# A two-layer expert MLP with a modulated 1x1 convolution: an earlier warm-up, and weight requests that wait for one another

**Trace summary.** The page is one execution under the profiler, slowest core; times in us unless marked ns, Lnnn a source line. Parts: engine busy times, 40 slices in busy tenths (PEclk is TensorE's granted clock), DMA queues, the critical chain, the costliest instruction groups (busy, mean ns, idle before and its releaser), DMA issues.

```text
span 275.4 us, 3870 instructions
## 1 busy us (share of the span) xinstructions
PE 270.1 (98%) x1324; PEld 230.6 (84%) x1324; DVE 180.4 (66%) x381; ACT 118.6 (43%) x221; POOL 21.8 (8%) x63
## 2 busy tenths in 40 slices
PE   7899999999999999999999999999999999999995
PEld 7688888788788888888888888889999888888895
DVE  3695879463698389857468656459888655337374
ACT  3754242222555555353534422256625232475831
POOL 2400000258700000000100000000000000000000
PEclk9999999999999999999999999999999999999999
DMA  6940000004413402240000340000020020000022
GB/s 177 381 171 2 0 1 0 2 0 136 172 14 140 155 0 56 102 155 0 2 2 14 142 155 2 4 2 2 2 79 2 0 79 2 2 0 4 4 76 76
DMA packets 5503, 15.97 MB, mean 58 GB/s; under 512 B 1248, under 2 KB 2016, under 8 KB 4448
## 3 DMA queue, kind: packets, MB, share of 16 engines
q1 hardware_dynamic: 5184, 15.26, 15.6%
q10 hardware_dynamic: 288, 0.26, 0.3%
HBM read 13.42 MB, written 2.10 MB: 56 GB/s over the span
## 4 chain that ended last, share of the span: by engine, by line
PE 95%; DMA 2%; DVE 1%; SPq 0%; ACT 0%; issue 0%; DVEq 0%
PE mlp L750 16%; PE hid L750 16%; PE mlp L752 16%; PE mlp L751 16%; PE hid L751 15%; PE hid L752 15%; DMA w_raw<-in_w1s_dram 2%; PE mlp L786 1%; SPq L270 0%; DVE w_lo L645 0%; ACT w_hi L426 0%; DVE acc L739 0%; PE mlp L797 0%; DVE rows_lo L735 0%; PE hid L797 0%
## 5 line engine op out<-in xcount | busy, mean ns | idle before, releaser
L506 ACT ACTIVATE gelu<-hid,b 128x512 f32<-128x512 f32 x64 | 44.0, 689 | 90.1 <-PE hid L752 90.1
L714 DVE CAST h_hi<-gelu 128x512 fp32r<-128x512 f32 x88 | 37.5, 426 | 64.2 <-ACT gelu L506 63.8
L750 PE MATMUL hid<-x_hi,w_hi 128*128 128x512 f32 (+1 forms) x190 | 72.5, 382 | 0.8 <-DVE w_lo L645 0.8
L751 PE MATMUL hid<-x_lo,w_hi 128*128 128x512 f32 (+1 forms) x190 | 71.9, 378 | 0.0
L752 PE MATMUL hid<-x_hi,w_lo 128*128 128x512 f32 (+1 forms) x190 | 71.8, 378 | 0.0
L752 PE MATMUL mlp<-h_hi,w_lo 128*128 128x512 f32 (+1 forms) x176 | 66.3, 377 | 0.0
L750 PE MATMUL mlp<-h_hi,w_hi 128*128 128x512 f32 (+1 forms) x176 | 66.3, 377 | 0.0
L751 PE MATMUL mlp<-h_lo,w_hi 128*128 128x512 f32 (+1 forms) x176 | 66.3, 377 | 0.0
L716 DVE TENSOR_TENSOR h_lo<-gelu,h_hi 128x512 fp32r<-128x512 f32 x88 | 61.6, 700 | 3.0
L750 PEld LDWEIGHTS hid<-x_hi,w_hi 128*128 128x128 f32 x190 | 35.7, 188 | 7.5 <-DVE w_lo L645 1.2
L752 PEld LDWEIGHTS hid<-x_hi,w_lo 128*128 128x128 f32 x190 | 35.7, 188 | 6.2
(11 more groups left out here) (141 smaller groups left out, 203.8 us busy)
## 6 DMA issues: line engine op xcount, KB each, us to landing
w_raw<-in_w1e_dram SPq DMA_DIRECT2D x4, 1024.0 KB, 4.8
w_raw<-in_w2e_dram SPq DMA_DIRECT2D x4, 1024.0 KB, 4.9
acc<-in_xt_dram SPq DMA_DIRECT2D x3, 512.0 KB, 8.4
out_dram<-acc SPq DMA_DIRECT2D x6, 256.0 KB, 2.1
w_raw<-in_w1s_dram SPq DMA_DIRECT2D x3, 256.0 KB, 6.3
w_raw<-in_w2s_dram SPq DMA_DIRECT2D x1, 768.0 KB, 7.9
acc<-in_xt_dram SPq DMA_DIRECT2D x2, 256.0 KB, 3.3
out_dram<-acc SPq DMA_DIRECT2D x3, 128.0 KB, 2.0
```

The source lines that it names most:

```text
L506: nc.scalar.activation(gelu[:, n % G_RING], hid_bank(n)[:], ACT.Gelu_apprx_tanh, bias=by).then_inc(gelu_ready, 1)
L714: v.tensor_copy(h_hi[:, n % H_RING], gelu[:, n % G_RING]).then_inc(h_hi_ready, 1)
L750: nc.tensor.matmul(to, s_hi, m_hi, start=first, stop=False)
L751: nc.tensor.matmul(to, s_hi, m_lo, start=False, stop=False)
```

**Starting point.**

| what | value |
|---|---|
| median of three runs | 276.24 us |
| the profiled execution's own time | 277.21 us |
| its span | 275.4 us |
| TensorE (PE) busy | 270.1 us (98%) |
| VectorE (DVE) busy | 180.4 us (66%) |
| ScalarE (ACT) busy | 118.6 us (43%) |
| PE in the chain that ended last | 95% |
| PE's waits by what ended them | 1.5 us identity tile, 0.8 us low weights, 0.2 us low rows at the end |

**Reference program.**

```python
for e in range(E):                       # E = 4, two have a weight other than 0
    h = gelu(x @ ew1[e] + eb1[e])        # 256 -> 1024
    out += w_be[:, e] * mask[e] * (h @ ew2[e] + eb2[e])
shared = gelu(x @ sw1 + sb1) @ sw2 + sb2
x = x + out + shared
w = weight * y / 16;  w = w * rsqrt(sum(w * w) + 1e-8)
x = x + einsum('boi,bil->bol', w, x.reshape(b, 256, 1024))
```

**Modification.** The warm-up reads a tile `warm` that VectorE fills with ones, in place of the identity that GpSimd builds, and has 8 products in place of 7; the wait for the identity stands behind it. The request for the small constants moves from the sync engine's queue to ScalarE's. First-layer chunks 3 and 4 are asked for when chunks 1 and 2 have landed, and second-layer blocks 2-7 when blocks 0-1 have. On ScalarE the rounding of the second layer's first chunk stands right behind block 0, and that of first-layer chunks 3 and 4 one block later each.

```diff
--- before.py
+++ after.py
@@ -59,7 +59,7 @@
 LAST_BY_SP, LAST_BY_ACT = LAST[:-1], LAST[-1]
 
 H_RING, HID_RING, G_RING = 4, 4, 3
-WARM_UPS = 7
+WARM_UPS = 8
 LAG = 3
 
 
@@ -149,6 +149,7 @@
         rows_hi = sb("rows_hi", [P, IC, HALF], F32R)
         rows_lo = sb("rows_lo", [P, IC, HALF], F32R)
         ident = sb("ident", [P, P])
+        warm = sb("warm", [P, P])
         table_warm = sb("table_warm", [P, 1])
         ones = sb("ones", [B, P])
 
@@ -168,6 +169,7 @@
         pool_step = sem("pool_step")
         dve_step = sem("dve_step")
         ident_ready = sem("ident_ready")
+        warm_ready = sem("warm_ready")
         consts_ready = sem("consts_ready")
         x_hi_ready = [sem(f"x_hi_ready{g}") for g in range(GROUPS)]
         x_lo_ready = [sem(f"x_lo_ready{g}") for g in range(GROUPS)]
@@ -271,11 +273,13 @@
             for k in (1, 2):
                 a, z = W1_CHUNKS[k]
                 sp.dma_start(w1_raw[:, a:z], w1s[:, a:z]).then_inc(sw1_landed[k], 16)
-            sp.dma_start(sm[:], small).then_inc(small_landed, 16)
             sp.dma_start(w2_raw[:, 0:2], w2s[:, 0:2]).then_inc(sw2_landed[0], 16)
+
             for k in (3, 4):
                 a, z = W1_CHUNKS[k]
+                sp.wait_ge(sw1_landed[k - 2], 16)
                 sp.dma_start(w1_raw[:, a:z], w1s[:, a:z]).then_inc(sw1_landed[k], 16)
+            sp.wait_ge(sw2_landed[0], 16)
             sp.dma_start(w2_raw[:, 2:8], w2s[:, 2:8]).then_inc(sw2_landed[1], 16)
             for g in range(1, GROUPS):
                 sp.dma_start(acc[:, g], xt[:, g]).then_inc(x_landed[g], 16)
@@ -409,6 +413,7 @@
         @block.scalar
         def _(act):
             act.dma_start(w1_raw[:, 0:1], w1s[:, 0:1]).then_inc(sw1_landed[0], 16)
+            act.dma_start(sm[:], small).then_inc(small_landed, 16)
             act.wait_ge(ident_ready, 1)
             nc.scalar.activation(table_warm[:], ident[:, 0:1], ACT.Gelu_apprx_tanh)
 
@@ -486,7 +491,7 @@
             high_x(0)
             high_w1(2)
 
-            after = {(0, 0): [(high_w1, 3), (high_w2, 0)], (0, 1): [(high_w1, 4)], (0, 2): [(high_w2, 1)],
+            after = {(0, 0): [(high_w2, 0)], (0, 1): [(high_w1, 3)], (0, 2): [(high_w1, 4), (high_w2, 1)],
                      (0, 3): [(high_w2, 2)], (0, 4): [(high_x, 1)], (0, 5): [(high_w2, 3)],
                      (1, 0): [(high_x, 2)], (1, 3): [(high_x, 3)],
                      (8, 5): [(copy_rows, 0)], (9, 5): [(copy_rows, 1)], (11, 1): [(keep_last_sums, 0)], (11, 5): [(copy_rows, 2)]}
@@ -681,6 +686,7 @@
                                                   in1=of_block(h_hi[:, n % H_RING], i0, i1), op0=ALU.mult, op1=ALU.subtract)
                 last.then_inc(h_ready, 1)
 
+            v.memset(warm[:], 1.0).then_inc(warm_ready, 1)
             v.memset(run_sum[:], 0.0).then_inc(dve_step, 1)
             chain[0] += 1
             high_w1(0)
@@ -744,7 +750,7 @@
         def _(pe):
             def warm_up(count):
                 for _ in range(count):
-                    nc.tensor.matmul(hid[0][:, 0:P], ident[:], ident[:], start=True, stop=True)
+                    nc.tensor.matmul(hid[0][:, 0:P], warm[:], warm[:], start=True, stop=True)
 
             def product(to, s_hi, s_lo, m_hi, m_lo, first, final):
                 nc.tensor.matmul(to, s_hi, m_hi, start=first, stop=False)
@@ -844,8 +850,9 @@
                      (11, 1): [(turn_last, 0)], (11, 5): [(turn, 2)]}
             EXPERT_LOADS = [(3, j) for j in (2, 3, 4, 5)]
 
+            pe.wait_ge(warm_ready, 1)
+            warm_up(WARM_UPS)
             pe.wait_ge(ident_ready, 1)
-            warm_up(WARM_UPS)
```

**Forecast.** TensorE was taken as the bound, working 270.1 of 275.4 us. Gains of 1.05 us (wait and restart) and 0.2 us (warm-up), less 0.2 us for sharing, gave 276.24 - 1.05 = 275.2 us, between 274.6 and 276.1.

**Effect.** Change in run time: -0.22%.

Over 20 executions each, the changed kernel took 276.15 us in the median (275.80 to 276.37) and the kernel before 276.53 us (275.89 to 277.41): a ratio of 0.9978 with a 95% interval of 0.9970 to 0.9987, that is 0.61 us less (0.36 to 0.83). Not every measure of the gap is as large: the means lie 0.57 us apart, the medians 0.38 us. The two traces differ by more than twice the 0.61 us: the profiled execution took 275.88 us with a span of 274.1 us, against 277.21 and 275.4 us.

A forecast was written before the change was run, and what follows sets the result against it.

The forecast's parts named there:

- the third block's wait: TensorE, between rows at 8.32 and 9.51 us, waits 0.79 us for a weight's low part; removing it gains about 0.95 us.
- slow restart: TensorE's slow restart after that wait at the start of the kernel; avoiding it was to gain 0.1 us.
- The stall as a single wait: At TensorE's start, one 0.79 us wait ended by landing, rounding and subtracting; later chunks have about 0.8 us to spare.
- The chunk's landing: First-layer weight chunk at the start: lands at 6.3 to 7 us instead of about 8.1 us, with three requests moved away.
- The 0.2 us set aside: Remainder taken off the gain for a first-layer chunk that still shares with second-layer weights: 0.2 us.
- The warm-up's 0.2 us: Warm-up starts some 0.45 us sooner; if TensorE's faster pace comes as much sooner, half of that, 0.2 us, is gained.
- The way to a slower end: Chained waits on landings delay later chunks, ScalarE holds up activations, TensorE waits about 1 us more: 277.0 us; slower 0.10.
- the input: At the kernel's start, the first real matmul still waits for the input's landing; no cost was set for it.

**Why the prediction was wrong.**

Forecast were 275.2 us (274.6 to 276.1) and a gain of 1.05 us; measured were 276.15 us and a gain of 0.61 us (0.36 to 0.83). Two terms are used below. The two-block chunk is the 256 KB of weights for the third and fourth first-layer blocks of the first step; ScalarE rounds it, VectorE subtracts, and then TensorE can begin the third block. The third block could start where TensorE, at its pace of 0.23 us a matmul, would have begun it without a wait.

**The main cause of the outcome: TensorE's start-up no longer stalls on weights.** In three traces of the kernel before, TensorE lost 1.06, 0.58 and 0.90 us from the third block on, most of it in waits for split weights; with the change it lost 0.00 us. With the new requests and ScalarE's new order but the old warm-up the kernel gained 0.44 us (ratio 0.9984) and lost nothing in its trace. The new requests alone gained 0.39 us, the new order alone 0.47 us, the new warm-up alone nothing (ratio 1.0005, 0.9992 to 1.0018).

**The step that failed: the stall of one execution was taken for the usual one.** The forecast read the third block's wait in one trace, 0.95 us of delay and 0.1 us of slow restart, and took that 1.05 us from 276.24 us, a median of three executions. The traced execution had taken 277.21 us; only 7 of 66 timed executions of that kernel took as long, and their median is 276.64 us. Two more traces of the unchanged kernel took 276.34 and 276.71 us and lost 0.58 and 0.90 us, so the three traces lose 0.85 us in the mean. The base was off too: the same kernel's 20 executions beside the changed one have a median of 276.53 us, which is 0.29 us of the 0.95 us by which the forecast missed. The warning stood in the table, 0.97 us between the profiled time and the median, and the forecast did not use it. Between the two traced executions themselves the reading closes: 277.21 - 1.06 (the stall) - 0.26 (the third block could start at 8.29 instead of 8.55 us) = 275.89 us, and the traced execution of the changed kernel took 275.88 us. That sum was made afterwards, with the 0.26 us read from the changed kernel's own trace, and only two of that kernel's 20 executions are shorter than 275.88 us.

The forecast also read 6.3 us as the landing time of the two-block chunk. That row is a median over three chunks; this chunk, asked for from about 2.1 us and rounded from 8.10 us, took about 6.0 us. With only ScalarE's order changed the same row reads 6.1 us, though the two-block chunk was rounded from 6.20 us already, so the row does not tell when that chunk lands.

**The stall as a single wait: too simple.** The forecast saw one wait, for the two-block chunk. In the trace with 276.34 us that chunk was early (rounded from 6.60 instead of 8.10 us) and TensorE did not wait for it, but ScalarE, working in order, stood 1.24 us before the next chunk, until 9.05 us, and TensorE paid most of the 0.58 us in pieces at 11.0 and 12.7 us. So an early chunk alone did not free the kernel before of its stall.

**The chunk's landing: right.** 6.3 to 7 us was the estimate; ScalarE began to round it at 6.31 to 6.44 us in the three traces with the new requests. The 0.2 us set aside for a chunk that still shares with other requests was not needed. That sharing is the reason is not shown: with the old requests the chunk was as early in one of five traces (6.20 us).

**The warm-up's 0.2 us: not shown.** TensorE's fast pace did come sooner with the new warm-up, at about 5.3 and 5.9 us in its two traces against 6.0 to 7.2 us in the six with the old one. The third block could start at 8.29 us in both, but with the old warm-up at 8.14 to 8.55 us (four traces with the old requests) and at 8.68 and 8.79 us (two with the new ones), so two traces do not tell a gain of 0.2 us from the spread. Two things held it back: TensorE's first product started 0.1 to 0.2 us later in both traces with the new warm-up (4.83 and 4.84 us against 4.65 to 4.74 us), and the second block then started at 6.80 us, right behind VectorE's subtraction for it that ended at 6.74 us. Alone the warm-up gains nothing; beside the other edits the medians of 276.15 us (with it) and 276.26 us (without) are too near to be told apart.

**The way to a slower end: half of it came, without a loss behind it.** The fear was that the later requests, each waiting for a landing, come late and hold up ScalarE. ScalarE does wait 1.35 us for the large second-layer request, until 13.15 us; TensorE lost nothing by it.

**A price that the forecast put at nothing: the input.** The forecast let the first input land as before. In the three traces with the new requests ScalarE began on the second half of that input 0.80 to 1.13 us after the first half; in the five with the old requests it was 0.67 to 0.78 us. In the trace with 1.13 us TensorE's matmuls on that half stood up to 0.59 us apart instead of 0.43 us, and the third block could start at 8.79 us, the latest of eight traces. What this takes from the gain in the usual execution is not measured.

What stays open: the mean stall of 0.85 us is more than the 0.61 us gained, and the changed kernel's median is 0.27 us above its traced execution. The late input is one candidate for both; a second trace of the changed kernel would be needed to tell.

**What to carry to other kernels.**

A trace is one execution. Before a wait is subtracted, set the profiled execution's own time beside the median; where they differ by as much as the wait, subtract from the profiled time, or trace the kernel again and see whether the wait is still there. And when an engine works in order through landings that come at uncertain moments, take away the whole sum of what the fast engine loses, not the first wait: here, in one trace, an early first landing left 0.58 of 1.06 us, most of it at the next two waits.

**What the runs showed of the hardware.**

The same 256 KB of weights, asked for at the same moment with the same requests behind it, could be rounded from 6.20, 6.60, 7.12, 8.10 and 8.15 us in five traces; with the later requests held back and the constants on the other queue, from 6.31, 6.38 and 6.44 us. The 128 KB chunk asked for just before it took 3.3 us in traces of both ends. In the two traces with the latest chunk, issuing the large second-layer request took the sync engine 1.30 and 0.99 us, in the other three 0.43 us. What delays the chunk by up to 2 us, and in some executions only, no run shows.

The moment at which TensorE gets fast differs between executions too. Starts of 128x512 matmuls stood 0.43 us apart at first and 0.23 us later; in the three traces of the kernel before, the change of pace came at about 6.0, 6.2 and 6.9 us, each time after a warm-up from 1.52 us on; in three more traces with that warm-up it came at about 6.7 to 7.2 us, and with the warm-up from 1.05 us at about 5.3 and 5.9 us. The Trainium skill, page "TensorE: Matmul & The Clock Gate", section "What you observe", says that this transition moves by about half a microsecond either way from run to run; the three traces of before agree, with 0.9 us between the earliest and the latest, and all six with that warm-up spread a little wider, over 1.2 us. The profile's clock column does not show the change of pace: in the second trace of before it has 1.00 for a slow stretch (4.70 to 5.60 us) as for a fast one (7.00 to 9.00 us), so the pace has to be read from the starts.

After a wait for weights the first matmul took 0.33 to 0.34 us to the next start instead of 0.23 us, in seven places of four traces, so that each of these stalls cost 0.1 us more than its idle time. By that, and this is an estimate, three short stalls cost 0.2 us more than one of their length.
